# Keys and values of two cross attentions computed from high and low halves

**Trace summary.** The page is one execution under the profiler, slowest core; times in us unless marked ns, Lnnn a source line. Parts: engine busy times, 40 slices in busy tenths (PEclk is TensorE's granted clock), DMA queues, the critical chain, the costliest instruction groups (busy, mean ns, idle before and its releaser), DMA issues. The chain is left out here.

```text
span 2681.2 us, 48451 instructions
## 1 busy us (share of the span) xinstructions
PE 2334.2 (87%) x15579; PEld 1885.1 (70%) x15579; DVE 1741.8 (65%) x4378; ACT 1342.6 (50%) x3314; POOL 462.9 (17%) x382
## 2 busy tenths in 40 slices
PE   7689999869999868887799998889989998999995
PEld 5467777658999755554677776677777777777774
DVE  2356766657888556666467676767676676767555
ACT  2156666645666435554566666434343433434341
POOL 3010000011111320000100000022222323232223
PEclk9799999979999979999899999899999999999998
DMA  3056655224666210000565563232231322222222
GB/s 105 0 136 127 123 120 120 58 81 138 218 211 207 83 53 1 0 0 0 136 126 123 121 122 82 73 90 71 90 94 67 94 82 83 78 85 76 70 63 69
DMA packets 201755, 246.49 MB, mean 92 GB/s; under 512 B 58481, under 2 KB 176706, under 8 KB 201602
## 3 DMA queue, kind: packets, MB, share of 16 engines
q1 hardware_dynamic: 198050, 235.37, 33.6%
q0 software_dynamic: 3552, 9.18, 1.2%
HBM read 202.95 MB, written 41.55 MB: 91 GB/s over the span
## 5 line engine op out<-in xcount | busy, mean ns | idle before, releaser
L793 ACT ACTIVATE cross_pr<-cross_sc,cross_mn 112x375 f32<-112x375 f32 x512 | 310.5, 607 | 231.2 <-DVE cross_mn L883 230.2
L2286 POOL TENSOR_TENSOR switch_gl<-switch_gb,switch_gh 128x896 fp32r<-128x896 f32 x128 | 275.3, 2151 | 682.6 <-ACT switch_gh L2467 682.6
L883 DVE CUSTOM_DVE_ANT_0 cross_sc<-cross_ps,cross_masked 112x375 f32<-112x375 f32 x512 | 272.8, 543 | 177.0 <-PE cross_ps L681 156.1
L2523 DVE SCALAR_TENSOR_TENSOR switch_vt<-switch_ps,switch_chosen,switch_vt 112x128 f32<-112x128 f32 x512 | 144.3, 344 | 281.9 <-PE switch_ps L106 276.5
L104 PE MATMUL switch_ps<-switch_gh,switch_ow 128*128 128x448 f32 x512 | 202.9, 396 | 99.4 <-DVE switch_yt L2568 67.6
L689 PE MATMUL cross_ps<-all_ident,cross_pr 112*125 112x112 f32 x1536 | 255.2, 275 | 23.5 <-DVE cross_pt L890 21.7
L689 PEld LDWEIGHTS cross_ps<-all_ident,cross_pr 112*125 112x125 f32 x1536 | 232.7, 189 | 45.2 <-DVE cross_pt L890 27.7
L681 PE MATMUL cross_ps<-cross_k,cross_q 96*112 96x376 f32 x512 | 221.9, 434 | 14.1 <-DMA cross_k<-cross_k_dram 11.0
L104 PE MATMUL switch_ps<-switch_vw,switchgates_xh 128*112 128x512 f32 x512 | 211.6, 413 | 5.1 <-ACT switch_vt L2446 5.1
L106 PE MATMUL switch_ps<-switch_vw,switchgates_xl 128*112 128x512 f32 x512 | 203.5, 398 | 0.0
L105 PE MATMUL switch_ps<-switch_vw,switchgates_xh 128*112 128x512 f32 x512 | 203.5, 397 | 0.0
(11 more groups left out here) (388 smaller groups left out, 5633.4 us busy)
## 6 DMA issues: line engine op xcount, KB each, us to landing
switch_gb<-switch_gt_rows SPq DMA_DIRECT2D x128, 448.0 KB, 3.6
experts_w_raw<-in_L_ffn_w_dram SPq DMA_DIRECT2D x42, 1024.0 KB, 5.7
cross_k<-cross_k_dram SPq DMA_DIRECT2D x96, 375.0 KB, 7.8
cross_k_dram<-cross_ks SPq DMA_DIRECT2D x32, 750.0 KB, 4.5
all_place<-in_ctx_dram SPq DMA_DIRECT2D x32, 375.0 KB
cross_q<-cross_q_dram SPq DMA_DIRECT2D x192, 56.0 KB, 4.4
all_place<-in_L_ffn_v_w_dram SPq DMA_DIRECT2D x16, 512.0 KB, 6.3
all_place<-in_L_ffn_o_w_dram SPq DMA_DIRECT2D x8, 1024.0 KB, 7.4
```

The costliest lines, as they stand in the source:

```text
L793: nc.scalar.activation(pr[:, h % NB, :], sc[:, h % NB, :], ACT.Exp, bias=mn[parity][:, h:h + 1], scale=-1.0, accum_out=rs[parity][:, h:h + ...
L883: nc.vector.tensor_tensor_reduce(out=sc[:, h % NB, :], in0=ps[0:T, SCORES + h % 2, 0:S2], in1=mask_of[:], scale=-0.25, scalar=3e38, op0=AL ...
L2286: pool.tensor_tensor(gl[u % 2][:], gb[u % RING][:], gh[u % 2][:].bitcast(F32), ALU.subtract)\
L2523: last = nc.vector.scalar_tensor_tensor(out=part, in0=ps[0:T, VALUES + 1, e * PW:(e + 1) * PW], scalar=chosen[h % 2][:, b, EH + e:EH + e + ...
```

**Timings so far.**

- median of 3 runs: 2683.79 us
- profiled execution, its own time: 2682.9 us
- its span in the trace: 2681.2 us
- granted TensorE clock, mean of the span: 0.947
- TensorE matmul busy: 2334.2 us, 87%
- VectorE busy: 1741.8 us, 65%
- ScalarE busy: 1342.6 us, 50%
- `cross0`: about 134 to 500 us of the span
- `cross1`: about 1280 to 1645 us of the span

**Reference program.**

```python
Q = split_heads(Query @ W_q.T)
K = split_heads(Key @ W_k.T)        # touched; Key is ctx_1024, 16 x 375 x 256
V = split_heads(Value @ W_v.T)      # touched; Value is ctx_1024
scores = einsum('bhqd,bhkd->bhqk', Q, K) / sqrt(16)
attn = softmax(where(mask == 0, -1e9, scores))
return einsum('bhqk,bhkd->bhqd', attn, V) @ W_o.T
...
kv = memory @ W_kv + b_kv           # touched; second layer, memory is ctx_1024
k, v = kv[..., :D], kv[..., D:]
```

**Change tried.** The key and value weights and the turned context are each kept as two fp32r tiles: a high one (a copy, rounded) and a low one (what the copy left). Each K and V product becomes three fp32r products: high with high, high with low, low with high. ScalarE makes the high halves and VectorE the low ones, with two more front units for VectorE in each batch (C0 and C1); the V units move one slot earlier on VectorE. The keys' product takes 376 columns in place of 375. The weights that come unturned in `cross1` are now copied too, also those of keys and values.

```diff
-        wt = [s.sb(f"w{n}", [P, DC, D]) for n in range(4)]
+        wt = {n: s.sb(f"w{n}", [P, DC, D]) for n in (QW, OW)}
+        split = {n: [s.sb(f"w{n}_{part}", [P, DC, D], F32R) for part in ("high", "low")] for n in (KW, VW)}
-        cx = s.sb("cx", [P, DC, S2])
+        cx = [s.sb(f"cx_{part}", [P, DC, KEYS], F32R) for part in ("high", "low")]
...
-        UNITS, ACT_UNITS, DVE_UNITS = 8, 5, 6
-        FIRST_UNITS, FIRST_DVE = 5, 3
+        UNITS, ACT_UNITS, DVE_UNITS = 8, 5, 8
+        FIRST_UNITS, FIRST_DVE = 5, 5
-        DVE_ORDER = {V0: 1, V1: 2, V2: 3, Q: 4, K0: 5, K1: 6}
+        DVE_ORDER = {V0: 1, V1: 2, V2: 3, C0: 4, C1: 5, Q: 6, K0: 7, K1: 8}
...
-            if u in (C0, C1):                                    # wait_front_read
-                engine.wait_ge(f_act, act_count(g, u))
-            else:
-                engine.wait_ge(f_dve, dve_count(g, u))
+            engine.wait_ge(f_dve, dve_count(g, u))
...
                 elif u in (V0, V1, V2):                          # TensorE
                     t = u - V0
                     for k in range(DC):
-                        last = nc.tensor.matmul(bank[0:KP, 0:D], cx[:, k, t * KP:(t + 1) * KP], w[VW][:, k, :],
-                                                start=k == 0, stop=k == DC - 1)
+                        last = split_product(nc, bank[0:KP, 0:D], [a[:, k, t * KP:(t + 1) * KP] for a in cx],
+                                             [a[:, k, :] for a in split[VW]], k == 0, k == DC - 1)
...
                     if u == K0:
-                        pe.wait_ge(f_act, act_count(g, C1))
+                        pe.wait_ge(f_dve, dve_count(g, C1))
                     for k in range(DC):
-                        last = nc.tensor.matmul(bank[:, 0:S2], w[KW][:, k, (u - K0) * P:(u - K0 + 1) * P], cx[:, k, :],
-                                                start=k == 0, stop=k == DC - 1)
+                        last = split_product(nc, bank[:, 0:KEYS], [a[:, k, (u - K0) * P:(u - K0 + 1) * P] for a in split[KW]],
+                                             [a[:, k, :] for a in cx], k == 0, k == DC - 1)
...
                 if u in (C0, C1):                                # ScalarE
-                    nc.scalar.copy(cx[:, u - C0, :], bank[:, 0:S2]).then_inc(f_act, 1)
+                    nc.scalar.copy(cx[0][:, u - C0, 0:S2], bank[:, 0:S2]).then_inc(f_act, 1)
...
+            for n in split:                                      # VectorE, once in a stage
+                dve.wait_ge(w_ready, w_copied.index(n) + 1)
+                nc.vector.tensor_sub(split[n][1][:].rearrange("p a b -> p (a b)"), raw_weights(n),
+                                     split[n][0][:].bitcast(F32).rearrange("p a b -> p (a b)")).then_inc(w_low, 1)
...
                     dve.wait_ge(f_act, act_count(g, u))          # VectorE, in each batch
-                    if u == Q:
+                    if u in (C0, C1):
+                        last = nc.vector.tensor_sub(cx[1][:, u - C0, 0:S2], bank[:, 0:S2],
+                                                    cx[0][:, u - C0, 0:S2].bitcast(F32))
+                    elif u == Q:
...
-            FRONT_AT = {5: V0, 6: V1, 7: V2, 11: Q, 13: K0, 15: K1}
+            FRONT_AT = {4: V0, 5: V1, 6: V2, 8: C0, 9: C1, 11: Q, 13: K0, 15: K1}
```

More of the change, by code:

```diff
@@ L401, in stage_cross_attention @@
         QW, KW, VW, OW = range(4)
-        wt = [s.sb(f"w{n}", [P, DC, D]) for n in range(4)]
-        w = [wt[n] if transposed[n] else wraw[:, n] for n in range(4)]
+        wt = {n: s.sb(f"w{n}", [P, DC, D]) for n in (QW, OW)}
+        w = {n: wt[n] if transposed[n] else wraw[:, n] for n in (QW, OW)}
+        split = {n: [s.sb(f"w{n}_{part}", [P, DC, D], F32R) for part in ("high", "low")] for n in (KW, VW)}
         biases = constants is not None
@@ L442, in stage_cross_attention @@
         dve_passed, sp_passed, pool_passed = s.sem("dve_passed"), s.sem("sp_passed"), s.sem("pool_passed")
-        w_turned, w_ready = s.sem("w_turned"), s.sem("w_ready")
+        w_turned, w_ready, w_low, cx_zero = (s.sem(n) for n in ("w_turned", "w_ready", "w_low", "cx_zero"))
         const_ready, mask_ready, v_zero = (s.sem(n) for n in ("const_ready", "mask_ready", "v_zero"))
@@ L470, in stage_cross_attention, with turned_count, raw_weights @@
         block = s.block()
+        w_copied = [n for n in (KW, VW, QW, OW) if n in split or transposed[n]]
+        def turned_count(n):
+            return sum(transposed[:n + 1])
+        def raw_weights(n):
+            return ps[:, n, :] if transposed[n] else wraw[:, n].rearrange("p a b -> p (a b)")
         def over_batches(engine, batch):
@@ L593, in _ @@
         def _(pool):
+            for part in cx:
+                last = pool.memset(part[:, :, S2:].bitcast(F32), 0.0)
+            last.then_inc(cx_zero, 1)
             for b in range(2):
@@ L642, in _ @@
                     last.then_inc(w_turned, 1)
-            pe.wait_ge(w_ready, sum(transposed))
+            pe.wait_ge(w_ready, len(w_copied))
+            pe.wait_ge(w_low, len(split))
+            pe.wait_ge(cx_zero, 1)
             def front(g, parity, u):
@@ L764, in _ @@
         def _(act):
[L765 to L768, removed]
+            if not all(transposed):
+                act.wait_ge(w_loaded, 16 * 4)
+            for n in w_copied:
+                if transposed[n]:
+                    act.wait_ge(w_turned, turned_count(n))
+                to = split[n][0] if n in split else w[n]
+                nc.scalar.copy(to[:].rearrange("p a b -> p (a b)"), raw_weights(n)).then_inc(w_ready, 1)
             if biases:
@@ L931, in batch @@
                 assert ch.n == (0 if first else CHAIN), ch.n
-            for u in (Q, K0, K1):
+            for u in (C0, C1, Q, K0, K1):
                 front(-1, 0, u)
-            for u in (V0, V1, V2, Q, K0, K1):
+            for u in range(UNITS):
                 front(0, 0 if u in (V0, V1, V2) else 1, u)
```

**Estimate beforehand.** The prediction took TensorE to bound the cross attentions. Products -29, early value reads -7, bunched subtractions +13 and stage starts +6 gave -17 us, a likeliest time of 2665 us, range 2640 to 2688 us.

**Outcome.** Faster: a run takes 1.5% less time than it did.

| | before | after |
|---|---|---|
| median | 2681.88 us (4 runs, 2677.88 to 2686.36) | 2641.88 us (4 runs, 2638.69 to 2643.67) |
| ratio to before | | 0.9849, 95% interval 0.9829 to 0.9869 |
| span of the profiled run, granted clock | 2681.2 us, 0.947 | 2639.5 us, 0.945 |
| TensorE, VectorE, ScalarE busy | 2334.2, 1741.8, 1342.6 us | 2290.0, 1773.9, 1345.0 us |
| a steady batch in `cross0` | 23.6 us | 22.2 us |

The change makes the kernel 40 us faster; 17 us had been forecast, and the range ended at 2640 us at its fast side. The period of a batch is read as the distance between two starts of GpSimd's `cross_rstd`, which runs once in each batch. Over the 15 distances of a stage these sum to 334.4 us before and 316.2 after in `cross0`, and to 336.4 and 317.4 in `cross1`: 37 of the 40 us lie there.

The account below looks back on a forecast made before the run.

Parts of the forecast that it names:

- TensorE sets the pace of the cross attentions: In both cross attentions, TensorE was taken as the limiting engine, busy 139.88 of 150 us against VectorE's 104.95.
- The early reads end TensorE's wait at the value units, 7 us: Value banks read one slot earlier on VectorE: most of TensorE's 5.7 us idle per stage goes, counted as -7 us.
- The split products save 0.9 us a batch, 29 us: Three value and two key units on TensorE save 0.48 + 0.44 us a batch, 29 us over 32 batches.
- The bunched subtractions in slots 8 and 9 give back 13 us: Two added VectorE subtractions a batch hold TensorE at times: 0.4 us a batch, 13 us lost.
- The 0.7 us for which VectorE was to idle ahead of each: Each subtraction stands behind a ScalarE copy, for which VectorE was expected to idle about 0.7 us.
- The longer start of each stage, 6 us: Two weight and two context subtractions in each stage's starting chain: 3 us each stage, 6 us added.
- the keys, counted with 14 us: Two key units a batch on TensorE, each 0.22 us shorter with split products, 0.44 us a batch.

**Why the prediction was wrong.**

The main cause of the gain is not the split products but the order of VectorE's work. A batch has 16 slots, one for each head, and every engine does the work that its slots list, in that order. The change also moved VectorE's reads of the banks of the three value units (V0, V1, V2) one slot earlier, and that move by itself, in the kernel of before, brought 28 of the 40 us (2653.5 us; a steady batch 22.6 in place of 23.6 us). The split products brought 12 us where they came without the move, and 14 us (the values alone) to 17 us (values and keys, in runs that spread over 13 us) by what it cost to take them out of the changed kernel.

- **TensorE sets the pace of the cross attentions: right as a whole, not behind the key units.** VectorE's busy time rose by an eighth (104.95 to 118.14 us in 150) while the batches became shorter. But what the batch takes behind the two key units hangs on when VectorE is done (below). The prediction also took a batch for 21.5 us; it was 23.6.
- **The early reads end TensorE's wait at the value units, 7 us: this is the step that failed, by a factor of four.** The mechanism was right, the size was not; the runs give 28 us. The 7 us were most of the idle time that one row (the matmuls of the value units) shows: 5.7 us a stage, 0.42 us each time. The record of the matmul ahead overlaps the next one's wait and covers part of it. Measured from start to start of the weight loads, TensorE lost 0.67 us at V2 in each batch (1.06 us before, 0.39 us with the move), as V2 needs the bank that VectorE had yet to read for V0. It lost another 0.31 us at the second turn of the context, C1 (0.69 and 0.38 us), which needs the bank of V2, and where the matmul's row shows no wait at all. Together this is 0.98 us a batch, the whole difference of 23.6 and 22.6 us. VectorE was late by its order and not by its load: it idled 1.31 us ahead of the minimum that stood in front of V0's read, while V0's product was ready.
- **The split products save 0.9 us a batch, 29 us: sized right for the units, wrong for the time.** The first key unit, K0, became 0.18 us shorter from its first matmul to the next unit's (1.37 to 1.19 us) and 0.24 us from weight loads to weight loads (1.46 to 1.22 us), and the three value units together 0.48 us. But behind K0 TensorE waits for VectorE's copy of turned probabilities, and behind the second key unit, K1, for the normalised rows: the idle time of its matmuls there went from 0.40 to 0.65 us and from none to 0.39 us. Both waits stood there before the change: ahead of the weight loads for the normalised rows TensorE had idled 0.7 us already. With the keys alone in fp32 again a batch took 22.2 to 22.3 us (2645.32 us), as with split keys (22.2 us, 2641.88 us); with the values alone in fp32 again it took 22.6 to 22.7 us (2655.53 us). Behind the values no such wait stood: all of their 0.48 us came through.
- **The bunched subtractions in slots 8 and 9 give back 13 us: wrong, it was nothing.** Cut from 375 to 8 columns, they left the kernel at 2641.61 us. The 0.7 us for which VectorE was to idle ahead of each did not come about (0.0 us in the trace), since ScalarE had copied that bank before VectorE was done with its minimum (in one batch at 278.70 us, against 279.02 us for the start of the subtraction). And the subtractions fell into time in which VectorE waits anyway: before the change it had idled 0.89 us ahead of the minimum of slot 9 and 1.66 us ahead of that of slot 11, afterwards 0.42 and 1.20 us, which is 0.93 us less for two subtractions.
- **The longer start of each stage, 6 us: too much.** The prediction had no row for it. From the last turn of the stage before to the first query unit, which stands behind the weight and context subtractions, it is 10.1 us before and 11.0 us after in `cross0`, and 8.4 and 9.1 us in `cross1`: under 2 us together. Up to the first `cross_rstd` of `cross0`, a stretch that already holds more than one batch and what was saved in it, it is 66.88 us before and 67.11 us after.

The two misses on the cost side (13 us and some 4 us) and the keys, counted with 14 us and worth nothing in a steady batch, nearly cancel, and that is luck; what is left of the error is the slot move. The FP8 and Floating Point Precision page of the Trainium skill (TensorE Precision Notes) gives a true fp32 product four passes through the array. If each of the three fp32r products is one such pass, a unit would be a quarter shorter, as an estimate by its rule. The key unit here became 13% shorter from its first matmul to the next unit's (1.37 to 1.19 us) and 17% from weight loads to weight loads (1.46 to 1.22 us): the same direction, and less. The Perfetto Trace Analysis page of the Trainium skill (Matmuls) says that "independent matmul groups should rotate through different PSUM banks so the ACT/DVE evacuation of one overlaps the next group's matmuls". The trace agrees with it as far as it goes: the units for the next batch had rotated through two banks from the start, and still lost 0.98 us a batch until the reader came earlier.

**What to carry to other kernels.**

When a diff moves work to other places in an engine's order beside its main idea, price the move by itself, and for every bank that it frees earlier look at all units that write it next, those too whose row shows no idle time. Price a wait on TensorE from start to start, against a place where the same neighbours meet without a wait, and not by the idle column or the busy share. For each unit that a change makes shorter, ask which wait comes next on the same engine: where the other engine's work ends at the same time as before, the saving is a longer wait.

**What the runs showed of the hardware.**

The profile put TensorE's matmul at 93% busy before and after (139.88 and 140.04 of 150 us), though 0.98 us a batch of waiting had gone. Its records overlap (a 256-column fp32r record lasts 0.28 us, and the next starts 0.12 us after it started), so the tails of earlier records cover short waits. The weight loads' rows showed more of the same wait (0.59 us against 0.42 us at V2, and 0.22 us against none at C1), and the distance of the starts all of it.

Six fp32r records of 376 columns, each with its own weight load, ran at 0.17 us each behind the first (0.26 us), and took 1.19 us with the step to the next unit, where four records of fp32 with 375 columns took 1.37 us.
